# Softmax sums from a column of ones in the context products of self-attention, instead of a reduction on VectorE

### What does this kernel compute?

```python
def sdpa(q, k, v, causal):
    scale = 1.0 / np.sqrt(q.shape[-1])
    scores = jnp.einsum('bhqd,bhkd->bhqk', q * scale, k)
    if causal:
        mask = jnp.tril(jnp.ones((q.shape[-2], k.shape[-2]), dtype=bool))
        scores = jnp.where(mask, scores, jnp.finfo(jnp.float32).min)
    p = jax.nn.softmax(scores.astype(jnp.float32), axis=-1).astype(q.dtype)
    return jnp.einsum('bhqk,bhkd->bhqd', p, v)
...
# 16 heads of 32; q, k, v from rms_norm(x) @ v_qkv or l_qkv, q and k rotated
ctx = sdpa(q, k, v, causal=True)
ctx = ctx.transpose(0, 2, 1, 3).reshape(b, l, H)
```

### Which lines change?

In stage c the context product swaps its operands: the transposed exponentials of a head (112x112) are the weights, and the values with their column of ones (112x33) are streamed. The result has tokens on partitions, 33 columns per head, eight heads to a PSUM bank, with the sum of the exponentials in the last column. The reduction on VectorE, ScalarE's copy of the context and TensorE's turn back are gone; VectorE takes the reciprocal from PSUM and scales from there. Both context banks now hold one batch, so the products of batch b wait for the output of batch b - 1 (before: b - 2). In stage e one semaphore becomes two, and those who waited for it wait for both.

```diff
@@ -1062,8 +1061,6 @@
                         act.wait_ge(c_pt, QUADS * (s - 1) + j + 1)
                         act.copy(c_prob_t[:, 4 * j:4 * j + 4, :], ps[0:SEQ, 4 + j % 2, 0:NT].rearrange(
                             "p (h s) -> p h s", h=4)).then_inc(c_pt_made, 1)
-                    act.wait_ge(c_ctx, s)
-                    act.copy(c_ctx_raw, ps[:, 6 + (s - 1) % 2, 0:NT].rearrange("p (t s) -> p t s", t=KT)).then_inc(c_raw, 1)
                 if s < BATCHES:
                     act.wait_ge(c_shifted, s + 1)
                     act.activation(c_prob[s % 2], c_prob[s % 2], ACT.Exp, scale=float(HD) ** -0.5).then_inc(c_exp, 1)
@@ -1119,20 +1116,14 @@
                 pe.wait_ge(c_pt_made, QUADS * b + j + 1)
                 if j == 0:
                     pe.wait_ge(c_v_loaded[b % 3], 16 * (b // 3 + 1))
-                    if b >= 2:
-                        pe.wait_ge(c_out, b - 1)
-                for i in range(4):
-                    h = 4 * j + i
-                    last = pe.matmul(ps[HD * i:HD * i + HD, 6 + b % 2, batch(j)], c_v[b % 3][:, h, 0:HD], c_prob_t[:, h, :],
+                    if b:
+                        pe.wait_ge(c_out, b)
+                for h in range(4 * j, 4 * j + 4):
+                    at = (h % 8) * (HD + 1)
+                    last = pe.matmul(ps[0:SEQ, 6 + h // 8, at:at + HD + 1], c_prob_t[:, h, :], c_v[b % 3][:, h, :],
                                      start=True, stop=True)
                 if j == QUADS - 1:
                     last.then_inc(c_ctx, 1)
-
-            def turn_out(b):
-                pe.wait_ge(c_raw, b + 1)
-                for t in range(KT):
-                    last = pe.transpose(ps[0:SEQ, 6 + b % 2, t * P:(t + 1) * P], c_ctx_raw[:, t, :], ident[:])
-                last.then_inc(c_turned, 1)
 
             pe.wait_ge(b_v, BLOCKS)
             turn_in(0)
@@ -1151,8 +1142,6 @@
                         context(b, j)
                 if s + 2 < BATCHES:
                     turn_in(s + 2)
-                if s:
-                    turn_out(s - 1)
 
         def c_dve(dve):
             def shift(b):
@@ -1162,31 +1151,25 @@
                 dve.wait_ge(*d_steps.now())
                 if b >= 2:
                     dve.wait_ge(c_pt, QUADS * (b - 1))
-                    dve.wait_ge(c_summed, b - 1)
                 dve.tensor_tensor(c_prob[b % 2].rearrange("p (m j) s -> p m j s", j=4), now,
                                   c_max[:].rearrange("p (m j) -> p m j", j=4).unsqueeze(3).to_broadcast([SEQ, KT, 4, SEQ]),
                                   ALU.subtract).then_inc(c_shifted, 1)
 
-            def sums(b):
-                dve.wait_ge(c_exp, b + 1)
-                dve.tensor_reduce(c_sum[:], c_prob[b % 2], AX_X, ALU.add).then_inc(c_summed, 1)
-                dve.wait_ge(c_summed, b + 1)
-                dve.reciprocal(c_rsum[:], c_sum[:]).then_inc(*d_steps.up())
-
             def output(b):
+                dve.wait_ge(c_ctx, b + 1)
+                now = ps[0:SEQ, 6:8, 0:8 * (HD + 1)].rearrange("p n (h d) -> p n h d", h=8)
+                dve.reciprocal(c_rsum[:].rearrange("p (n h) -> p n h", n=2), now[:, :, :, HD]).then_inc(*d_steps.up())
                 dve.wait_ge(*d_steps.now())
-                dve.wait_ge(c_turned, b + 1)
                 if b >= 2:
                     dve.wait_ge(c_scattered[b % 2], 16 * (b // 2))
-                dve.tensor_tensor(c_tok[b % 2].rearrange("p (h d) -> p h d", h=HEADS),
-                                  ps[0:SEQ, 6 + b % 2, :].rearrange("p (h d) -> p h d", h=HEADS),
-                                  c_rsum[:].unsqueeze(2).to_broadcast([SEQ, HEADS, HD]), ALU.mult).then_inc(c_out, 1)
+                dve.tensor_tensor(c_tok[b % 2].rearrange("p (n h d) -> p n h d", n=2, h=8), now[:, :, :, 0:HD],
+                                  c_rsum[:].rearrange("p (n h) -> p n h", n=2).unsqueeze(3).to_broadcast([SEQ, 2, 8, HD]),
+                                  ALU.mult).then_inc(c_out, 1)
 
             for s in range(BATCHES + 1):
                 if s < BATCHES:
                     shift(s)
                 if s:
-                    sums(s - 1)
                     output(s - 1)
...
@@ -1538,7 +1521,8 @@
             def scores(b, u):
                 if u == 0:
-                    pe.wait_ge(e_kq_lo, 3 * (b + 1))
+                    pe.wait_ge(e_q_lo, 2 * (b + 1))
+                    pe.wait_ge(e_k_lo, b + 1)
...
             def keys_queries_low(b):
-                dve.wait_ge(e_kq_hi, 3 * (b + 1))
-                low(dve, e_k_parts[b % 3][1], ps[:, 4:6, 0:CEVEN], e_k_parts[b % 3][0]).then_inc(e_kq_lo, 1)
+                dve.wait_ge(e_k_hi, b + 1)
+                dve.wait_ge(e_q_hi, 2 * (b + 1))
+                low(dve, e_k_parts[b % 3][1], ps[:, 4:6, 0:CEVEN], e_k_parts[b % 3][0]).then_inc(e_k_lo, 1)
```

More of the change, by code:

```diff
@@ L164, in build_xattn @@
         t_ss, t_rstd = sb("t_ss", [P, 2, TB]), sb("t_rstd", [P, 2, TB])
-        c_max, c_sum, c_rsum = (sb(f"c_{n}", [SEQ, HEADS]) for n in ("max", "sum", "rsum"))
+        c_max, c_rsum = sb("c_max", [SEQ, HEADS]), sb("c_rsum", [SEQ, HEADS])
         e_negmax, e_rsum = sb("e_negmax", [SEQ, 2, HEADS]), sb("e_rsum", [SEQ, HEADS])
@@ L989, in build_xattn @@
             "c_tq", "c_tk", "c_q", "c_k", "c_s", "c_shifted", "c_exp"))
-        c_pt, c_pt_made, c_ctx, c_raw, c_turned, c_out, c_summed = (sem(n) for n in (
-            "c_pt", "c_pt_made", "c_ctx", "c_raw", "c_turned", "c_out", "c_summed"))
+        c_pt, c_pt_made, c_ctx, c_out = (sem(n) for n in ("c_pt", "c_pt_made", "c_ctx", "c_out"))
         c_scattered = [sem(f"c_scattered{i}") for i in range(2)]
@@ L996, in build_xattn @@
         c_prob = [fv(10496 + 1792 * i, (HEADS, SEQ), SEQ) for i in range(2)]
-        c_prob_t, c_ctx_raw = fv(14080, (HEADS, SEQ), SEQ), fv(15872, (KT, SEQ))
+        c_prob_t = fv(14080, (HEADS, SEQ), SEQ)
         c_tok = [fv(16320 + 512 * i, (DIM,), SEQ) for i in range(2)]
@@ L1382, in build_xattn @@
         e_m_loaded, e_cq_loaded = ([sem(f"e_{n}_loaded{i}") for i in range(2)] for n in ("m", "cq"))
-        e_m_hi, e_m_lo, e_k, e_v, e_kq_hi, e_kq_lo, e_v_act, e_v_dve = (sem(n) for n in (
-            "e_m_hi", "e_m_lo", "e_k", "e_v", "e_kq_hi", "e_kq_lo", "e_v_act", "e_v_dve"))
+        e_m_hi, e_m_lo, e_k, e_v, e_k_hi, e_k_lo, e_v_act, e_v_dve, e_q_hi, e_q_lo = (sem(n) for n in (
+            "e_m_hi", "e_m_lo", "e_k", "e_v", "e_k_hi", "e_k_lo", "e_v_act", "e_v_dve", "e_q_hi", "e_q_lo"))
         e_s, e_maxed, e_mx, e_mxt, e_mxt_made, e_st, e_exp, e_ctx, e_raw, e_turned, e_normed, e_back = (sem(n) for n in (
@@ L1457, in keys_queries_high @@
                 act.wait_ge(e_k, b + 1)
-                act.copy(e_k_parts[b % 3][0], ps[:, 4:6, 0:CEVEN]).then_inc(e_kq_hi, 1)
+                act.copy(e_k_parts[b % 3][0], ps[:, 4:6, 0:CEVEN]).then_inc(e_k_hi, 1)
                 hi = e_q_parts[b % 3][0].rearrange("p (t x) s -> p t x s", t=CT)
@@ L1461, in keys_queries_high @@
                     act.activation(hi[:, :, x, :], ps[:, 4:6, CEVEN:CEVEN + SEQ], ACT.Copy,
-                                   scale=cmask[:, x:x + 1]).then_inc(e_kq_hi, 1)
+                                   scale=cmask[:, x:x + 1]).then_inc(e_q_hi, 1)
             def values(b):
@@ L1685, in keys_queries_low @@
                     dve.scalar_tensor_tensor(lo[:, :, x, :], ps[:, 4:6, CEVEN:CEVEN + SEQ], cmask[:, x:x + 1],
-                                             hi[:, :, x, :].bitcast(F32), ALU.mult, ALU.subtract).then_inc(e_kq_lo, 1)
+                                             hi[:, :, x, :].bitcast(F32), ALU.mult, ALU.subtract).then_inc(e_q_lo, 1)
             def values(b):
```

### What did one profiled run look like?

The page is one execution under the profiler, slowest core; times in us unless marked ns, Lnnn a source line. Parts: engine busy times, 40 slices in busy tenths (PEclk is TensorE's granted clock), DMA queues, the critical chain, the costliest instruction groups (busy, mean ns, idle before and its releaser), DMA issues.

```text
span 2424.0 us, 46441 instructions
## 1 busy us (share of the span) xinstructions
PE 2186.6 (90%) x19368; PEld 1831.5 (76%) x19368; DVE 1341.0 (55%) x1887; ACT 1068.8 (44%) x1842; POOL 840.7 (35%) x706
## 2 busy tenths in 40 slices
PE   5899987999779979987888888888799999999998
PEld 4899976887656658876777777776678888888887
DVE  4555546787579984425655565554345335344342
ACT  4344434433167754533455444444444434334332
POOL 1101116667413114521122111110464554554553
PEclk8999998999989989998999999999899999999999
DMA  6334425556444436541111111110553443443331
GB/s 198 130 118 135 134 79 202 199 202 221 164 141 139 136 109 239 225 149 55 40 38 48 38 40 44 42 32 17 188 168 110 142 141 112 136 147 113 105 121 44
DMA packets 107057, 293.56 MB, mean 121 GB/s; under 512 B 14424, under 2 KB 18360, under 8 KB 100216
## 3 DMA queue, kind: packets, MB, share of 16 engines
q1 hardware_dynamic: 86624, 229.63, 29.2%
q0 software_dynamic: 18720, 60.29, 6.9%
q10 hardware_dynamic: 1504, 0.68, 0.1%
HBM read 221.36 MB, written 69.18 MB: 120 GB/s over the span
## 4 chain that ended last, share of the span: by engine, by line
PE 64%; DVE 24%; DMA 4%; ACT 3%; issue 2%; POOL 2%; SPq 1%; POOLq 0%; DVEq 0%; ACTq 0%
PE ps L109 17%; PE ps L111 16%; PE ps L110 16%; DVE e_negmax L1663 5%; PE ps L1587 4%; PE ps L1550 3%; DVE f_arena L1166 3%; DVE c_max L1161 3%; DVE f_arena L962 3%; DVE r_arena L177 2%; DVE c_sum L1172 2%; PE ps L1569 2%; DMA f_arena<-mem_t 1%; PE ps L607 1%; DVE f_arena L958 1%
## 5 line engine op out<-in xcount | busy, mean ns | idle before, releaser
L109 PE MATMUL ps<-r_arena 128*128 128x512 f32 (+6 forms) x2410 | 901.4, 374 | 40.4 <-DVE r_arena L177 18.7
L177 POOL TENSOR_TENSOR r_arena<-f_arena,r_arena 128x512 fp32r<-128x512 f32 (+1 forms) x438 | 585.9, 1361 | 870.7 <-ACT r_arena L1454 436.1
L110 PE MATMUL ps<-r_arena 128*128 128x512 f32 (+6 forms) x2410 | 884.4, 367 | 0.0
L111 PE MATMUL ps<-r_arena 128*128 128x512 f32 (+6 forms) x2410 | 884.2, 367 | 0.0
L109 PEld LDWEIGHTS ps<-r_arena 128*128 128x128 f32 (+2 forms) x2410 | 458.6, 190 | 124.5 <-issue 25.5
L111 PEld LDWEIGHTS ps<-r_arena 128*128 128x128 f32 (+2 forms) x2410 | 456.4, 189 | 65.8
L110 PEld LDWEIGHTS ps<-r_arena 128*128 128x128 f32 (+2 forms) x2410 | 457.5, 190 | 61.9
L199 ACT CAST r_arena<-f_arena 128x512 fp32r<-128x512 f32 x400 | 236.0, 621 | 196.8 <-PE ps L111 131.2
L1663 DVE TENSOR_REDUCE e_negmax<-ps 112x3 f32<-112x1125 f32 (+1 forms) x160 | 225.0, 1406 | 173.2 <-PE ps L1550 173.0
L1473 ACT ACTIVATE f_arena<-ps 125x1792 f32<-125x1792 f32 x96 | 159.9, 1665 | 103.0 <-PE ps L1572 103.0
L1947 DVE SCALAR_TENSOR_TENSOR f_arena<-f_arena,ps 128x512 f32<-128x512 f32 (+1 forms) x88 | 57.5, 653 | 234.7 <-ACT f_arena L1838 234.7
(11 more groups left out here) (197 smaller groups left out, 2669.1 us busy)
## 6 DMA issues: line engine op xcount, KB each, us to landing
f_arena<-weights SPq DMA_DIRECT2D x400, 256.0 KB, 3.0
f_arena<-rows SPq DMA_DIRECT2D x14, 1160.0 KB, 5.2
f_arena<-qk_rows SPq DMA_DIRECT2D x32, 448.0 KB, 3.9
f_arena<-mem_e SPq DMA_DIRECT2D x32, 376.0 KB, 3.0
f_arena<-mem_t SPq DMA_DIRECT2D x16, 750.0 KB, 10.0
f_arena<-mem_n SPq DMA_DIRECT2D x8, 1500.0 KB
h_rows<-f_arena SPq DMA_DIRECT2D x7, 1160.0 KB, 4.2
f_arena<-h_rows SPq DMA_DIRECT2D x7, 1160.0 KB, 5.3
```

The costliest lines, as they stand in the source:

```text
L109: first = pe.matmul(out, w_hi, x_hi, start=start, stop=False)
L110: pe.matmul(out, w_hi, x_lo, start=False, stop=False)
L111: return first, pe.matmul(out, w_lo, x_hi, start=False, stop=stop)
L177: return engine.tensor_tensor(out, source, high.bitcast(F32), ALU.subtract)
```

### How long did it take before?

| | |
|---|---|
| time, median of 3 runs | 2426.77 us (2422.35 to 2427.08) |
| the profiled execution: its time, its span | 2425.85 us, 2424.0 us |
| mean granted clock of TensorE | 0.969 |
| busy share of the span: PE, weight loads, DVE, ACT, POOL | 90%, 76%, 55%, 44%, 35% |
| in 690 to 890 us (stage c), of 200 us: PE, weight loads, DVE, ACT, POOL | 184.92, 135.62, 197.02, 153.03, 44.82 us |
| granted clock in 690 to 890 us | 1.00 |
| in one step of stage c: idle of the weight loads before the first transposes of the exponentials | 0.33 us |
| in one step: loads of the turn of the context | 0.45 us |

### What was predicted before the run?

TensorE was to bound self-attention in place of VectorE: a loop of 6.6 - 0.3 + 1.9 = 8.2 us against 6.93, +39 us over 31 batches, about 1 us back in the tail; 2465 us predicted, range 2446 to 2478 us.

### What happened to the run time?

Change in run time: +1.9%.

The kernel after the change takes 2469.99 us (median of 8, 2462.0 to 2477.4), against 2425.18 us before it (median of 8): the ratio is 1.0187, with a 95% interval of 1.017 to 1.0204. The change makes the kernel slower by 45 us.

The account below looks back on a forecast made before the run.

Parts of the forecast that it names:

- Main cause: Self-attention context products: each head takes 112 columns, nothing runs side by side; 32 passes per batch, 3.1 us.
- VectorE stops being the bound: Self-attention: without the 2.01 us sum, VectorE's work falls to about 4.9 us per batch, below TensorE's.
- TensorE was close behind: Self-attention, if neighbouring loads overlap enough: TensorE's loop about 6.45 us, kernel 2412 us; chance of faster 0.05.
- The length of a step: Self-attention loop per batch: 6.6 - 0.3 + 1.9 = 8.2 us, 1.25 us over 6.93; +39 us for 31 batches.
- The stretch of the context products: TensorE, per batch: from 1.88 us to 3.75 us, as 3.1 us passes, 0.4 us transposes, 0.25 us gaps.
- The rest of the loop: TensorE's other work per batch, kept from the old 6.6 us, less about 0.3 us of wait ahead of the transposes.
- the spacing of the loads: Context products: weight loads start 0.096 us apart, read from one 112x112 product with 32 moving columns.
- The clock was taken to stay at full speed: TensorE in self-attention: the sum uses times from the old profile, with no term for a slower clock.
- The tail: End of self-attention: the last batch's shorter tail gives back about 1 us.
- The split semaphores of cross-attention: Cross-attention stage: the split semaphores still wait for the same copies, so no effect.

### Why the forecast time was right, and two of its steps were not

The forecast was 2465 us, slower by 39 us; 2469.99 us was measured, slower by 45 us. The time and the main mechanism held, but one term of the sum was too large, and the loss by the slow clock, which the sum did not have, made up for it. That the time came within 5 us is in part luck: with the clock at full speed (66 columns streamed per product, nothing else changed) the kernel was 25 us slower than the one before, not 39, which would be about 2450 us, at the lower end of the range.

**Main cause.** The context products changed from 32-column weights, four heads side by side in the array, to weights of 112 columns, which take the whole array, one load after the other. This holds. A batch has 32 such passes, 0.098 us apart, and their stretch grew from 1.88 to 3.42 us (before, 16 loads took 0.35 us; now 24 take 2.44 us). With only their width put back to 32 columns (which leaves out most tokens) and all the rest of the change kept, the kernel took 2404.8 us, 65 us less than the changed kernel and 0.8% below the one before; the clock's falls went too, so this is the price of both. With 66 instead of 33 columns streamed per product the loads took the same 0.86 and 2.44 us and the step the same 7.71 us, so the loads set the pace and not the stream. The Trainium skill, TensorE: Matmul & The Clock Gate, section "LDWEIGHTS (loading the stationary operand)", has the load time grow with the number of weight columns alone, columns / 1.2 in ns, an estimate of 93 ns for 112; the trace's spacing of 0.098 us from load to load agrees nearly, though the record of each lasts 0.178 us and overlaps the next. The Trainium skill, TensorEngine Tiling (Array Packing), section "Performance Considerations", advises, where the streamed side is small, to swap the operands and tile the columns: two ways at 64 columns, four ways at 32. The kernel before the change had that form, and these two kernels measure what it is worth here: the change undid it.

**VectorE stops being the bound.** This holds. It lost 2.01 us of reduction per batch and now waits for TensorE, 48.8 us ahead of 22 maximum reductions and 25.8 us ahead of the reciprocals.

**TensorE was close behind.** The forecast put TensorE's own loop before the change at about 6.45 us once the context's turn is gone, and so the gain to be had at 15 us at best. Taking the sum away from the kernel before, with the turn and all else kept, brought the step from 6.93 to only 6.72 us (6.95 us where ScalarE casts weights) and the time to 2419.75 us, 0.999 (0.9977 to 1.0003) of the one before. The relief was worth nothing that can be measured, even without its price. The 6.45 us does not follow from the forecast's own terms, though: TensorE's 6.6 us less the 0.3 us of waiting is 6.3 us. With the context weights narrow and the turn gone the step was in fact 6.22 to 6.29 us, outside the stretch with casts, and the kernel took 18 us less than the one before (2404.8 against 2422.91 us); it streams 33 columns per product where the one before streams 112, so the two are not quite the same work.

**The length of a step was mis-sized.** The forecast had 8.2 us, so 39 us for 31 batches; at full clock it is 7.70 us, and 22.5 us for the 30 steps between reductions. The stretch of the context products was put at 3.75 us and is 3.42 us: the 0.25 us of gaps in it do not exist, as there is no idle time ahead of any of its loads, and the four transposes in it add about 0.3 us (3.42 less 32 x 0.098), not 0.4. The rest of the loop was taken from the old step with its waits, and is shorter too: from the third group of transposes to the first product it is 0.34 us, against 0.53 us before. Of the terms of this sum only the spacing of the loads, read from two passes in the setup, was right.

**The clock was taken to stay at full speed.** This failed. Over 690 to 890 us the clock before was 1.00, and the forecast has no term for a slower one. After the change TensorE's clock fell from 2.4 to 1.2 GHz for about 3.4 us in ten of 30 steps, each 1.66 us longer: 16.6 us. The records show the engine busy ahead of a fall and in it, and for 194.28 of 200 us in all; but what it does before each fall is to load 112 columns in order to stream 33. Streaming 66 columns per product, with nothing else changed, removed every fall in the steps (clock 1.00 instead of 0.91) and 22 us of the time. Leaving the engine idle for 0.5 us more per step did not remove the falls but raised what they cost in the 30 steps from 16.6 to 26.8 us (clock 0.88), and the kernel took 2492.41 us. Idle time alone is not the cause: the kernel before was busy for less (184.92 of 200 us) at a clock of 1.00, and so was the one with 32-column weights (153.46 of 180 us). So the falls here come with too little work streamed through the array, not with an engine too busy; why the narrow weights with the same 33 columns keep the full clock was not taken apart. The Trainium skill, TensorE: Matmul & The Clock Gate, section "Part 1: The HAM clock gate", has the two levels of 1.2 and 2.4 GHz; the trace agrees, with 0.50 and 1.00 in its windows. The measured 45 us are then about 25 us for the loads (2447.64 against 2422.91 us, without falls) and about 20 us for the clock, each give or take the few us of the intervals. The profiled execution, with a mean clock of 0.963, was the fastest of its kind; the slowest, 2477.4 us, had 0.958.

**The tail.** The forecast took off 1 us for the copy and the turn of the last batch. That did not show. From the last maximum to the last scatter it was 13.4 us before, but the clock was 0.50 there from 896.7 us on. At full clock it was 11.9 us with the old products (the kernel before without the sum) and 12.4 us with the new ones (66 columns streamed), so the tail grew by 0.5 us, as the last batch has the wider loads too. In the changed kernel it was 16.3 us, as the last batch's products ran at 1.2 GHz (24 loads in 4.61 us instead of 2.44).

**The split semaphores of cross-attention.** No effect that shows, as forecast; no run changed them alone. From the first to the last scatter of that stage it is 563.7 us before and 561.0 us after; two of the experiments span the same range, 560.2 us with the old semaphores (the kernel without the sum) and 564.2 us with the new ones (66 columns).

What stays open: why in the profiled execution the last fall among the steps ends at 856 us, with seven more steps of 7.70 us and the same make behind it. No run here shows it.

### What carries over to other kernels?

Before work is moved from the bounding engine to a matmul's spare column, ask what the operand order does to the array: small weights that ran side by side become full-width loads in a row, and here 32 of them cost 1.5 us a batch where the reduction that they replaced was worth 0.2. Ask also how far behind the next engine is; a kernel with the disputed work simply left out shows the most that this relief can gain. And where a stream of loads with few moving columns appears, look at the granted clock over short windows, not at TensorE's busy share alone.

### What did the runs show of the hardware that was not expected?

- TensorE's clock fell to half in a stretch where the engine was busy for 194.28 of 200 us, more than before the change (184.92 us at full clock), and where each weight load of 112 columns served 33 streamed ones. Doubling the streamed columns was free in time per step (7.71 against 7.70 us) and kept the clock at 2.4 GHz: the kernel got 22 us faster by doing more work.
- Idle time added to TensorE cost more than itself: 0.49 us per step (8.19 - 7.70) would be about 15 us in 30 steps, and the kernel became 22 us slower (2469.99 to 2492.41 us). The clock fell as often, ten times in 30 steps, but for about 6.8 us each time instead of 3.4.
